# Splitting a layer's weights by ScalarE and VectorE in pieces instead of by GpSimd, ahead of a graph kernel's main loop

**Profile.** The page is one execution under the profiler, slowest core; times in us unless marked ns, Lnnn a source line. Parts: engine busy times, 40 slices in busy tenths (PEclk is TensorE's granted clock), DMA queues, the critical chain, the costliest instruction groups (busy, mean ns, idle before and its releaser), DMA issues.

```text
span 571.5 us, 13818 instructions
## 1 busy us (share of the span) xinstructions
PE 518.0 (91%) x4688; PEld 443.5 (78%) x4688; DVE 436.4 (76%) x1156; ACT 249.5 (44%) x672; POOL 231.1 (40%) x340
## 2 busy tenths in 40 slices
PE   1788969969999999999999999999999885999995
PEld 1456746758899998889989888998889764888884
DVE  4668399868799999999998999998999773374303
ACT  0457356843555554455554455554455312422230
POOL 5770397202334444543444543444543225202502
PEclk9989799988999999999999999999999877899999
DMA  8733311223210011110011111111110003200301
GB/s 257 257 113 103 110 46 53 71 84 117 87 58 28 30 58 55 55 55 29 31 50 55 55 55 36 36 38 55 55 42 30 1 29 101 62 0 28 94 7 37
DMA packets 30092, 36.61 MB, mean 64 GB/s; under 512 B 4008, under 2 KB 25333, under 8 KB 29930
## 3 DMA queue, kind: packets, MB, share of 16 engines
q1 hardware_dynamic: 26826, 29.90, 16.1%
q0 software_dynamic: 2128, 5.22, 3.0%
q10 hardware_dynamic: 1104, 1.06, 0.7%
HBM read 21.84 MB, written 14.32 MB: 63 GB/s over the span
## 4 chain that ended last, share of the span: by engine, by line
PE 52%; DVE 20%; issue 12%; POOL 7%; ACT 3%; DMA 3%; DVEq 1%; POOLq 0%; ACTq 0%; SPq 0%
DVE e L921 8%; PE bank L1574 6%; PE bank L1437 6%; PE bank L1447 5%; PE bank L1534 5%; PE bank L1585 5%; PE bank L1536 5%; PE bank L1354 3%; PE bank L1402 3%; DMA xn<-in_x 2%; POOL e L470 2%; PE bank L1506 1%; ACT hid L720 1%; PE bank L1456 1%; PE bank L1508 1%
## 5 line engine op out<-in xcount | busy, mean ns | idle before, releaser
L921 DVE TENSOR_TENSOR e<-iota_n,blk 128x1024 f16<-128x1024 f16 x320 | 183.2, 633 | 1.1 <-ACT blk L665 0.4
L1534 PE MATMUL bank<-xn,adj 128*128 128x257 f16 x400 | 91.5, 276 | 0.9 <-issue 0.9
L1536 PE MATMUL bank<-xn,adj 128*128 128x256 f16 x400 | 91.4, 275 | 0.0
L675 ACT ACTIVATE adj<-bank 128x320 f16<-128x320 f32 x152 | 58.6, 441 | 67.2 <-PE bank L1402 67.2
L1447 PE MATMUL bank<-w,hid 128*128 128x256 f32 x320 | 78.1, 388 | 0.0
L720 ACT ACTIVATE hid<-bank,colt,w1rt 128x128 f32<-128x128 f32 x160 | 60.0, 459 | 27.6 <-PE bank L1437 27.6
L1447 PEld LDWEIGHTS bank<-w,hid 128*128 128x128 f32 x320 | 58.7, 193 | 6.4
L1437 PE MATMUL bank<-x1t,w 128*128 128x128 f16 x960 | 59.5, 224 | 0.4 <-issue 0.4
L1402 PEld LDWEIGHTS bank<-e 128*128 128x128 f16 x1216 | 53.1, 100 | 6.6 <-issue 0.4
L1437 PEld LDWEIGHTS bank<-x1t,w 128*128 128x128 f16 x960 | 56.5, 101 | 0.6 <-issue 0.5
L1402 PE MATMUL bank<-e 128*128 128x80 f16 x1216 | 56.4, 202 | 0.3 <-ACT adj L675 0.3
(11 more groups left out here) (228 smaller groups left out, 980.1 us busy)
## 6 DMA issues: line engine op xcount, KB each, us to landing
xq_d<-hid SPq DMA_DIRECT2D x40, 128.0 KB, 1.7
io<-xq_d SPq DMA_DIRECT2D x40, 128.0 KB, 2.2
xb_d<-xb SPq DMA_DIRECT2D x20, 256.0 KB, 2.1
io<-in_x SPq DMA_DIRECT2D x19, 128.0 KB, 2.1
out<-xb SPq DMA_DIRECT2D x19, 128.0 KB, 1.9
f<-in_f SPq DMA_DIRECT2D x2, 1024.0 KB, 8.1
xn<-in_x SPq DMA_DIRECT2D x3, 640.0 KB, 12.6
rowt<-in_rows SPq DMA_DIRECT2D x1, 1152.5 KB, 8.1
```

Source lines behind the costliest of these rows:

```text
L675: A.activation(adj[:, a.par, :, w * WPU * W:(w + 1) * WPU * W], pW[w % 2][:, 0:WPU * KEYS].rearrange("p (d c) -> p c d", c=NT), ACT.Copy). ...
L921: i = V.tensor_tensor(oh[:, w % OH, :, :].rearrange("p e (m r) -> p e m r", r=DUP), iota_n[:, 0:n].rearrange("p (m r) -> p m r", r=DUP).un ...
L1534: T.matmul(pG[:, 0:D + 1], adj[:, a.par, c, :], xn16[:, c, D:2 * D + 1], start=(c == 0), stop=False)
L1536: i = T.matmul(pG[:, 0:D], adj[:, a.par, c, :], xn16[:, c, 0:D], start=False, stop=(c == NT - 1))
```

**Starting point.**

| | before |
|---|---|
| time, median of 3 runs | 569.56 us (567.64 to 569.72) |
| profiled execution, its own time | 573.19 us |
| its span | 571.5 us |
| busy: TensorE matmul / weight load | 518.0 us (91%) / 443.5 us (78%) |
| busy: VectorE / ScalarE / GpSimd | 436.4 us (76%) / 249.5 us (44%) / 231.1 us (40%) |

**Reference program.**

```python
xn = _layernorm(x, axis=-1)
x = x + _L0_gnn_ref(xn, edge_index, W_l, W_r, b_r) + _L0_mix_ref(xn[None], ...)[0]
x = x + _L0_ffn_ref(_layernorm(x, axis=-1)[None], ...)[0]

# in _L0_mix_ref, behind the attention
x = _layernorm(x + out, ln1_g, ln1_b)
ff = jax.nn.relu(x @ W1 + b1) @ W2 + b2        # W1 is 256 x 1024
x = _layernorm(x + ff, ln2_g, ln2_b)
```

**Patch.** The sum of squares is taken in four pieces in steps 3 and 4, and the edge pieces move behind it. The offset matmuls move to steps 5 and 6, the scale to step 7. ScalarE makes the high part in eight pieces of 256 columns, two in each of steps 9, 10, 11 and 13; VectorE makes the low part in eight pieces in steps 10 to 16. GpSimd keeps only five small operations for the scale. `FIND` goes from 11 to 12; edge group 0 is transposed in step 12, groups 1 to 4 in the loop's first step, with group 1 in another bank.

```diff
-FIND = 11
+FIND = 12
+PIECE = 256
...
-            for k in range(DK):
-                by = w1sg[:, k:k + 1].broadcast_to([P, H])
-                G.tensor_tensor(w1[:, 0, k, :], f1[:, k, :], by, ALU.mult).then_inc(s["w1h"], 1)
-                G.tensor_tensor(f1[:, k, :], f1[:, k, :], by, ALU.mult).then_inc(s["w1g"], 1)
-                pool.wait_ge(s["w1h"], k + 1)
-                pool.wait_ge(s["w1g"], k + 1)
-                G.tensor_tensor(w1[:, 1, k, :], f1[:, k, :], w1[:, 0, k, :], ALU.subtract).then_inc(s["w1l"], 1)
...
+            def high_part(h):
+                k, c = h // 4, h % 4 * PIECE
+                A.activation(w1[:, 0, k, c:c + PIECE], f1[:, k, c:c + PIECE], ACT.Copy,
+                             scale=w1sg[:, k:k + 1]).then_inc(s["w1h"], 1)
...
-                if n in (FIND, FIND + 2):
-                    source_columns((n - FIND) // 2)
+                if n in (FIND - 3, FIND - 2, FIND - 1, FIND + 1):
+                    if n == FIND - 3:
+                        act.wait_ge(s["w1r"], 5)
+                    for h in range(2):
+                        high_part((0, 1, 2, None, 3)[n - FIND + 3] * 2 + h)
                 if n == FIND:
+                    source_columns(0)
...
+            def low_part(h):
+                k, c = h // 4, h % 4 * PIECE
+                dve.wait_ge(s["w1h"], h + 1)
+                V.scalar_tensor_tensor(out=w1[:, 1, k, c:c + PIECE], in0=f1[:, k, c:c + PIECE], scalar=w1sg[:, k:k + 1],
+                                       in1=w1[:, 0, k, c:c + PIECE], op0=ALU.mult,
+                                       op1=ALU.subtract).then_inc(s["w1l"], 1)
...
-            between = {1: lambda: statistics_of(1), 2: rest_of_statistics, 3: chunk_of_source, 4: row_of_source,
-                       5: edge_keys, 6: keys_with_chunk, 7: keys_from_zero, 8: count_found, FIND - 2: first_layer_norms,
-                       FIND - 1: all_found}
+            between = {1: lambda: statistics_of(1), 2: rest_of_statistics, 3: lambda: two_squares(0),
+                       4: lambda: two_squares(2), 5: sources, 6: edge_keys, 7: keys_with_chunk, 8: keys_from_zero,
+                       9: count_found, FIND - 1: all_found}
...
+                if st.n == 7:
+                    scale_of_weights()
                 if st.n in between:
                     between[st.n]()
-                if st.n in (FIND, FIND + 2):
-                    key_columns((st.n - FIND) // 2)
+                for h in {FIND - 2: (0,), FIND - 1: (1, 2), FIND: (3,)}.get(st.n, ()):
+                    low_part(h)
+                if FIND < st.n <= FIND + 4:
+                    low_part(st.n - FIND + 3)
+                if st.n == FIND:
+                    key_columns(0)
...
-                    for g in range(2, WG):
+                    for g in range(1, WG):
                         key_columns(g)
...
+            def offset_of_hidden(m):
+                if m == 0:
+                    pe.wait_ge(s["w1q"], 1)
+                for k in range(DK):
+                    i = T.matmul(pE[1][:, 8 + m:9 + m], f1[:, k, m * P:(m + 1) * P], ln1c[:, 1, k:k + 1], start=(k == 0),
+                                 stop=(k == DK - 1))
+                if m == HK - 1:
+                    pe.wait_ge(s["const"], 8)
+                    T.matmul(pE[1][:, 0:5], ones[:, :], w1sq[:, :], start=True, stop=True).then_inc(s["w1b"], 1)
...
             def qkv(st):
+                if st.n in (5, 6):
+                    for m in range(4):
+                        offset_of_hidden((st.n - 5) * 4 + m)
                 if st.n == FIND - 1:
                     edges_found()
-                if st.n in (FIND, FIND + 2):
-                    transpose_edges((st.n - FIND) // 2)
+                if st.n == FIND:
+                    transpose_edges(0)
...
+                    if not after_first(t1):
+                        pe.wait_ge(s["scop"], WG)
...
-                        for g in range(2, WG):
+                        for g in range(1, WG):
                             transpose_edges(g)
```

More of the change, by code:

```diff
@@ L247, in gps_layer @@
         ln1c = sb("ln1c", [P, 2, DK])
-        w1sq = sb("w1sq", [P, 2])
+        w1sq = sb("w1sq", [P, 5])
         w1tot = sb("w1tot", [P, 2])
@@ L318, in gps_layer @@
         pW, pG, pX, pN, pH, pY = bank[0:2], bank[2], bank[3], bank[4], bank[5:7], bank[7]
-        pS, pK = [[b[:, u * TPW * GW:(u + 1) * TPW * GW] for b in (bank[7], bank[7], bank[5], bank[6], bank[7])]
+        pS, pK = [[b[:, u * TPW * GW:(u + 1) * TPW * GW] for b in (bank[7], bank[3], bank[5], bank[6], bank[7])]
                   for u in range(2)]
@@ L327, in gps_layer @@
             xn2 wsum w base keys over cmp cnt_t digit mask tots totc pre slots ohb picked sids sidc wsc ybj T3 T3c F1 gel F2 yoc yo
-            f_in w1_in ln1_in sh1 sh3 w1q w1b w1n w1g w1h w1l w1r x1l xbg scop kcop rows2_in xnb x1b
+            f_in w1_in ln1_in sh1 sh3 w1q w1t w1b w1n w1g w1h w1l w1r x1l xbg scop kcop rows2_in xnb x1b
             sdeg sx ssrc sdst sg soh smm sc sacc""".split()
@@ L408, in load_store @@
                 if st.j is None and st.n == 3:
-                    sp.wait_ge(s["w1l"], DK)
+                    sp.wait_ge(s["w1l"], 2 * HK // 2)
                     sp.dma_start(f1[:, :, :], f_1.rearrange("(k p) n -> p k n", p=P)).then_inc(s["f_in"], 16)
@@ L699, in _ @@
                     first_adj(n - UNIT0)
-            act.wait_ge(s["scop"], 2)
-            act.wait_ge(s["kcop"], 2)
+            act.wait_ge(s["scop"], 1)
+            act.wait_ge(s["kcop"], 1)
             act.wait_ge(s["w1r"], 5)
@@ L839, in count_found, with squares @@
                                        op0=ALU.is_lt, op1=ALU.mult, accum_out=cov[:, :]).then_inc(s["cov"], 1)
[L841 to L848, removed]
+            def squares(h):
+                k, c = h // 2, h % 2 * 2 * PIECE
+                if h == 0:
+                    dve.wait_ge(s["w1_in"], 16)
+                i = V.tensor_tensor_reduce(out=w1[:, 1, k, c:c + 2 * PIECE], in0=f1[:, k, c:c + 2 * PIECE],
+                                           in1=f1[:, k, c:c + 2 * PIECE], scale=1.0, scalar=0.0, op0=ALU.mult, op1=ALU.add,
+                                           accum_out=w1sq[:, h:h + 1])
+                if h == 3:
+                    dve.wait_ge(s["ln1_in"], 16)
+                    i = V.tensor_tensor_reduce(out=w1tot[:, :], in0=ln1c[:, 0, :], in1=ln1c[:, 0, :], scale=1.0, scalar=0.0,
+                                               op0=ALU.mult, op1=ALU.add, accum_out=w1sq[:, 4:5])
+                    i.then_inc(s["w1q"], 1)
@@ new lines, in scale_of_weights @@
+            def scale_of_weights():
+                dve.wait_ge(s["w1b"], 1)
+                V.tensor_tensor(b1c, pE[1][:, 8:8 + HK], b1c, ALU.add)
+                link(V.tensor_copy(w1tot[:, 1:2], pE[1][:, 4:5]))
+                V.tensor_reduce(out=w1tot[:, 0:1], in_=pE[1][:, 0:4], axis=mybir.AxisListType.X,
+                                op=ALU.add).then_inc(s["w1t"], 1)
+                dve.wait_ge(s["w1t"], 1)
+                V.tensor_scalar(w1nn[:, :], w1tot[:, 0:1], w1tot[:, 1:2], 1e-30, ALU.mult, ALU.add).then_inc(s["w1n"], 1)
@@ L850, in all_found @@
+            def low_part(h):
[4 more added lines that the diff above has]
+                                       op1=ALU.subtract).then_inc(s["w1l"], 1)
             def all_found():
                 dve.wait_ge(s["const"], NCONST)
-                dve.wait_ge(s["w1b"], 1)
@@ L853, in all_found @@
-                V.tensor_tensor(b1c, pE[0][:, 8:8 + HK], b1c, ALU.add)
-                link(V.tensor_copy(w1tot[:, :], pE[0][:, 4:6]))
-                V.tensor_scalar(w1nn[:, :], w1tot[:, 0:1], w1tot[:, 1:2], 1e-30, ALU.mult, ALU.add).then_inc(s["w1n"], 1)
                 dve.wait_ge(s["tot"], 1)
@@ L868, in rest_of_statistics, with sources, two_squares @@
                 statistics_of(3)
-            between = {1: lambda: statistics_of(1), 2: rest_of_statistics, 3: chunk_of_source, 4: row_of_source,
-                       5: edge_keys, 6: keys_with_chunk, 7: keys_from_zero, 8: count_found, FIND - 2: first_layer_norms,
-                       FIND - 1: all_found}
+            def sources():
+                chunk_of_source()
+                row_of_source()
+            def two_squares(h):
+                squares(h)
+                squares(h + 1)
+            between = {1: lambda: statistics_of(1), 2: rest_of_statistics, 3: lambda: two_squares(0),
+                       4: lambda: two_squares(2), 5: sources, 6: edge_keys, 7: keys_with_chunk, 8: keys_from_zero,
+                       9: count_found, FIND - 1: all_found}
             def qkv(st):
@@ L1304, in transpose_edges @@
                 pe.wait_ge(s["flag"], 1)
-                wait(pe, s["scop"], {1: 1, 4: 2}.get(g, 0))
+                wait(pe, s["scop"], int(g == 4))
                 for part, e in ((pS[g], e_a), (pK[g], e_d)):
@@ L1314, in edges_found @@
                 pe.wait_ge(s["const"], NCONST)
```

(4 more changed lines are left out.)

**Estimate beforehand.** TensorE was taken to set the pace ahead of the loop where undisturbed. Savings of 10.5 and 9.1 us, together 19.6, less 9.7 coming back, leave about 10 us: 559.5 us, range 555 to 564.

**Outcome.** The kernel now needs 1.5% less time.

The changed kernel takes 561.05 us (median of 4 runs, 560.53 to 562.03) against 569.64 us in the same comparison: a ratio of 0.985, with an interval of 0.982 to 0.989, so 6 to 10 us less. The two profiled executions lie further apart, 571.5 against 558.7 us of span, because the one of before took 573.19 us, 3.6 us above its median; of the 12.8 us, 10.8 are there when the loop starts (118.11 against 107.29 us) and 2.0 come behind it, where the change only adds a column copy, so these 2.0 are not its gain.

A forecast was written before the change was run, and what follows sets the result against it.

The forecast's parts named there:

- Steps 13 to 16 would be 9.1 us shorter: Ahead of the main loop: 23.28 us against 14.20 undisturbed, VectorE being slowed by GpSimd's split of the weights; 9.1 us saved.
- Steps 10 and 11 were 10.5 us over: Ahead of the main loop: 17.10 us against 6.56 for two plain steps; removing the disturbance saves 10.5 us.
- What comes back, 9.7 us: Costs ahead of the loop and in its first step, set against the 19.6 us saved: 9.7 us in all.
- The wait for the squares in step 5: Where the offset matmuls move to, TensorE waits for the squares, whose weights land late: 1.5 us by estimate.
- The offset matmuls, moved to steps 5 and 6: In steps 5 and 6 TensorE is full as well, so the moved offset matmuls cost 4.7 us there.
- GpSimd's additions beside VectorE: GpSimd's bias additions start earlier and slow VectorE in steps 8 and 9, perhaps 2 us.
- The low parts in windowed steps: Four low parts in steps with a one-hot window, where VectorE has little room: about 1 us.
- The fourth column copy in the loop's first step: One more column copy in the main loop's first step: 0.5 us.
- The way to a slower kernel, eight low parts at 2.35 us each: All eight VectorE low parts run beside GpSimd's additions, costing 18.8 us: about 578 us; chance of slower 0.03.

**Why the prediction was right, and which terms were off.**

**The main cause is that GpSimd no longer runs long operations beside VectorE.** The change takes the splitting of the weights off GpSimd, and moves the squares, offset matmuls and scale that come before it to earlier steps. With the split alone taken off GpSimd, the kernel before fell from 568.96 to 560.9 us (ratio 0.986, interval 0.983 to 0.988); with six operations of the old shapes put back on GpSimd in the changed kernel, whose output nobody reads, the time was 569.89 us instead of 561.05, that of the kernel before (ratio 1.001, interval 0.999 to 1.003). The move of the squares, offsets and scale to early steps, with the split left on GpSimd, measured 568.88 us (ratio 1.000, interval 0.996 to 1.004): no gain that can be measured. What is lost is not the waiting for the parts but VectorE's time: in the kernel with those six unread operations, VectorE's operations of 0.42 us took 2.11 and 2.34 us, each ending about 0.3 us behind a GpSimd operation of about 2 us. The Trainium skill, page "SBUF — State Buffer", section "Who interferes with whom", says that a VectorE instruction with two inputs in SBUF contends with a GpSimd instruction that reads SBUF, and that of the two the later is held until the earlier is done. The traces agree: 2.11 us for such an operation beside GpSimd, and 0.41 us, unchanged, for the one that takes one of its two inputs from a PSUM bank. VectorE's normalising operation, which has one tensor input, was slowed as well, to 2.13 us from 0.41, so two tensor inputs are not the only case.

**Steps 13 to 16 would be 9.1 us shorter, as VectorE is no longer slowed there by GpSimd's split.** Right: they went from 23.12 to 14.32 us, 8.8 less, and TensorE sets the pace there again. (The forecast's 23.28 us took its end from the chain of waits, where that matmul stands 0.16 us later than in the timeline.)

**Steps 10 and 11 were 10.5 us over, by a wait for the squares, the offset matmuls and a low clock, and moving these early would be a gain of its own, larger than its price.** The block went, though a little less was won: the two steps lost 8.3 us (17.10 to 8.81), as GpSimd's bias additions reach into step 10. The step that failed is to count this as a gain beside the other. With the split still on GpSimd, an early scale only lets the split start early: steps 7 to 11 took 29.6 us there, 27.0 us in the kernel before and 19.3 us in the changed one. With the split off GpSimd the early move brought nothing measurable either: 561.05 us for the whole change and 560.9 us for the kernel with the split alone, which also places its pieces some steps later. The traces of these two, of executions of 560.66 and 565.88 us, show what the move was paid with: 9.7 us less in steps 10 and 11, but 7.7 us more until step 6 and 1.2 us more in step 12.

**What comes back, 9.7 us.** The wait for the squares in step 5 was 1.67 us (1.5 forecast). The offset matmuls, moved to steps 5 and 6, took 1.95 and 1.84 us, 3.8 instead of 4.7, at a higher clock: 1.00 was granted in both halves, 0.76 in the block before. The sum left out the low clock, which came along: right behind the first half (37.50 to 41.92 us) the granted clock was 0.61, and TensorE's next work in step 5 took 3.00 and 1.65 us, where in the kernel with the split alone, at 1.00, it took 1.88 and 1.05: a loss of 1.7 us. Step 5 took 8.7 to 10.3 us in all four traces with the early offsets, 5.06 and 3.38 us in the two without. GpSimd's additions beside VectorE were put at 2 us in steps 8 and 9; they begin at 55.82 us, in step 9: steps 7 to 9 are 0.5 us longer in all, and step 10 is 2.0 us longer (5.26 us against 3.28), with VectorE operations of 0.94 us in it. The low parts in windowed steps were put at 1 us and cost nothing: those steps stay at 3.64 us. Not in the sum was step 12, 1.2 us longer, with a 0.51 us wait for the flag and the transposes of group 0, which stood in step 11 before. The fourth column copy in the loop's first step cost what was said: 1.92 against 1.47 us.

**The total.** 559.5 us was forecast and 561.05 measured, a gain of 8.6 us where about 10 were forecast. That it came this close is in part luck. Taken by parts, the sum gives the split 6.1 us (9.1 less 3 for the additions and the low parts) and the early move 3.8 (10.5 less 4.7, 1.5 and 0.5); the runs gave 8.1 us for the split alone and nothing measurable for the rest. In the traces the loop starts 10.8 us earlier, but that does not confirm the sum, as the execution profiled before was 3.6 us above its median; executions of that kernel took between 567.16 and 575.41 us in 19 runs. The way to a slower kernel, eight low parts at 2.35 us each, did not happen: they took 0.47 to 0.48 us each, but for a pair of 1.18 us, when GpSimd's additions came one per step.

**What stays open.** Whether the early squares and offsets add anything once the split is off GpSimd. In the traces the loop starts at 107.29 us with the whole change and at 109.43 us with the split alone, but the second is of an execution of 565.88 us, 5.0 above its kernel's median; the times show no difference: 561.05 and 560.9 us, with intervals that overlap. The move of one edge group into the loop's first step was not measured alone either; put back in step 13 it made that step 2.8 us longer, through a wait for a shared bank, at 563.57 us in a single run.

**What to carry to other kernels.**

When VectorE shares a lockstep with other engines, look for its operations that take several times their usual length and lay GpSimd's timeline beside them: if the long ones end with GpSimd's operations, GpSimd is not a free place for bulk work, and pieces on ScalarE and VectorE in steps with a little room can be cheaper. Before two savings are added, ask whether each survives without the other: the early scale brought nothing measurable, neither while what it released still held VectorE (568.88 us against 568.96) nor beside the split's removal (561.05 against 560.9). Here the moved work took its wait and a low clock along (1.67 and 1.7 us in step 5), so the step that it moves to is to be priced with both. An added run of operations on the suspected engine, whose output nobody reads, tells a shared path from a wait for data.

**What the runs showed that was not expected.**

The granted clock of TensorE in the same steps of the same program differs between executions, and with it the length of these steps. The table of stretches, in the kernel before and in the one with the split alone (columns: stretch, length, busy time and instructions of the five engines, granted clock, DMA share, GB/s), over steps whose program is the same in both:

```profile
33.60:42.60 9.00, 8.50 (x37) 5.75 (x37) 7.43 (x18) 5.39 (x18) 5.90 (x23) 0.81 0.27 88
```

```profile
32.80:39.50 6.70, 6.66 (x36) 4.71 (x36) 6.53 (x18) 5.39 (x18) 5.36 (x27) 1.00 0.32 99
```

Both start behind a wait of TensorE; the first ran partly at the lower level (1.2 GHz), the second wholly at 2.4 GHz, and it is 2.3 us shorter. In the block of step 10 it was the other way round: the same 32 offset matmuls took 4.67 us before and 6.09 us with the split alone, at a granted clock of 0.76 and 0.58. So of the 8.7 us by which the loop starts earlier with the split alone, 3.1 lie ahead of step 7, where the programs are the same, and are not the split's; the 7.7 us of steps 13 to 16 are.
